# An attention kernel on eight Trainium2 cores: the context scales of four heads by one transposition of 32-fold written inverse sums, in place of four strip products

## The chip, the cores and the metric

One Trainium2 chip, all eight of its cores. The metric is the device time in microseconds (us) of the slowest core. The cores don't talk to each other: each computes 256 of the 4 x 512 rows of the result.

## The reference

For each of four batches of 512 tokens with 512 features (fp32):

- normalise x by rows, project to queries, keys and values, attend with 16 heads of 32 features and a mask, project, add to x;
- normalise, attend in the same way over a second sequence `ctx_2048`, project, add;
- normalise, a gelu layer 512 to 2048 to 512, add;
- one attention of a single head of 512 features over `ctx_2048` with weights of its own, projected, times alpha, added.

The part that matters here is the softmax of the first two attentions:

```python
scores = einsum('bhqd,bhkd->bhqk', q, k) / sqrt(HD)
scores = scores * mask - 10000.0 * (1.0 - mask)
probs = softmax(scores, axis=-1)
ctx = einsum('bhqk,bhkd->bhqd', probs, v)
```

The kernel divides by the sum of the exponentials after the product with the values: the context of a head is made with unnormalised exponentials, features on the partitions and tokens along the row, and then multiplied by one over the token's sum.

## The kernel before, in words

Each core has `R` = 256 rows in `QT` = 2 tiles of 128 tokens. Products that need fp32 accuracy are cut into a high and a low fp32r part and made of three passes. The two 16-head attentions run as 16 slots (`SLOTS`), numbered 0 to 15: for each of two attentions, two tiles of tokens and four groups of `GH` = 4 heads. The engines run streams of their own, with semaphores between them; the order in each stream is written out by hand, and unrelated products (projections for later stages, `filling`, L965 and L983) fill TensorE's gaps by the table `GAPS`. Unit u = 4s + j is head j of slot s.

In slot s the engines do this, in this order:

- TensorE (`pe`): fill; turn the probabilities of the previous slot's units 2 and 3 (`turn`, L1092, four 128x128 transpositions each; the first of the two waits for `ctx_done` of the slot before that); fill; turn unit 0; fill; turn unit 1; fill; `turn_scales(s - 1)` (L1101); `contexts(s - 1)` (L1114, 32-column strips); `scores_of_four(s + 1)` (L1078, 32-row strips), which waits until VectorE has added the mask term of all four units of slot s.
- ScalarE (`act`): copies of turned units to SBUF (`take`, L512), exponentials (`exponent`, L502), other roundings in fixed places (L461, L463, L479, L485), and near the slot's end `take_scales(s - 1)` (L521), which copies the scales from PSUM to `scaled` once the contexts are made.
- VectorE (`dve`): `apply_mask` of units 0 and 1 (L724), `add_away` 0 (L735), mask 2, add 1, then `invert(s - 1)` (L745), then what the slot has for `early` and `in_the_middle`, mask 3, add 2, add 3, what it has for `at_the_end`, and `scale_contexts(s - 1)` (L750). Among `early`, `in_the_middle` and `at_the_end` are `rest_of_rows` (L716, slots 6, 10, 14), `query_rows` (L666, slots 7, 11), `residual` and `moments` (L685 to L695, slots 5, 9, 13), `take_values` (L679), rests of keys (L650, L652) and `normalise` (L706, L710, slots 5, 9, 13).
- GpSimd: `cut_contexts` (L306, L308) cuts the scaled contexts in two parts, between roundings of weights.

Who reads the fixed pieces: `turn_queries(t)` (L1001) reads what `query_rows` wrote; `cross_q` (L983, first `ps<-w,xT`) waits for `rest_of_rows`; in slot 14 a product of `last_v` (L983) takes the bank that `rest_of_rows(2)` reads.

The inverse sums lie in `inv`, 128 tokens on the partitions by 4 heads, two buffers. The scales must lie like the contexts, with features on the partitions, 32 partitions to a head, so each of four fp32 products has one column of `inv` spread over 32 columns as its stationary operand and the identity as the moving one, and writes its strip of 32 partitions.

Slots begin, by the first mask on VectorE, at 41.96, 49.59, 58.13, 66.65, 75.76, 84.05, 93.43, 102.17, 110.98, 118.83, 129.22, 137.67, 146.53, 155.06, 164.42 and 173.45 us of the span.

Of the kernel before, what the change touches and what calls it, by code (L numbers as in the profile page):

```python
# [18 lines left out]
ALU = mybir.AluOpType  # L19
# [3 lines left out]
P = 128  # L23
B, S, H = 4, 512, 512
NH, HD = 16, 32
HALVES = CORES // B
R = S // HALVES
QT = R // P
KT = S // P
C = H // P  # L30
GH = P // HD
# [97 lines left out]
def ring_slot(n):  # L129
    return (n if n < ENC else n - 1) % W_SLOTS  # L130
# [9 lines left out]
def build(nc, a, out):  # L140
    with ExitStack() as ctx:
        def sb(name, shape, dt=F32):
            return ctx.enter_context(nc.sbuf_tensor(name, shape, dt))

        def sem(name):
            return ctx.enter_context(nc.semaphore(name))


        start = -(-nc.sbuf_base // ALIGN) * ALIGN
# [19 lines left out]
        ident = sb("ident", [P, P])  # L169
        scaled = sb("scaled", [P, 2, P])  # L170
        least = sb("least", [P, TILES])
        rowsum = sb("rowsum", [P, 2, GH])
        inv = sb("inv", [P, 2, GH])
        by = sb("by", [P, QT])
        stats = sb("stats", [P, KT, 6])
        mv = sb("mv", [P, KT, 2])
# [30 lines left out]
        scale_bank = ps[:, 4, 0:P]  # L207
# [20 lines left out]
        inv_done, scale_turned, scale_done = (sem(n) for n in ("inv_done", "scale_turned", "scale_done"))  # L228
# [4 lines left out]
        last_inv, by_done, stored = sem("last_inv"), sem("by_done"), sem("stored")  # L233

        column = lambda name, i: cols[:, COLUMN[name] + i:COLUMN[name] + i + 1]
# [409 lines left out]
        def _(dve):  # L645
# [93 lines left out]
            def invert(s):  # L739

                dve.wait_ge(probs, GH * (s + 1))
                if s >= 2:

                    dve.wait_ge(scale_turned, s - 1)
                dve.reciprocal(inv[:, s % 2], rowsum[:, s % 2]).then_inc(inv_done, 1)  # L745

            def scale_contexts(s):

# [116 lines left out]
            for s in range(SLOTS):  # L865
                u = s * GH
                apply_mask(u)
                apply_mask(u + 1)
                add_away(u)
                apply_mask(u + 2)  # L870
                add_away(u + 1)
                if s:
                    invert(s - 1)
                early(s)
                in_the_middle(s)
                apply_mask(u + 3)
                add_away(u + 2)
                add_away(u + 3)
                at_the_end(s)
                if s:  # L880
                    scale_contexts(s - 1)
            invert(SLOTS - 1)
            scale_contexts(SLOTS - 1)

# [37 lines left out]
                dve.tensor_tensor(last_pT[:, LO, :, tokens(t)], turn_bank(t).rearrange("p (k q) -> p k q", k=KT),  # L922
                                  last_pT[:, HI, :, tokens(t)].bitcast(F32), ALU.subtract).then_inc(last_lo, 1)
            dve.wait_ge(last_probs, QT)
            dve.reciprocal(inv[:, 0, 0:QT], rowsum[:, 0, 0:QT]).then_inc(last_inv, 1)
            dve.wait_ge(last_inv, 1)
            dve.tensor_scalar(by[:], inv[:, 0, 0:QT], column("alpha", 0), None, ALU.mult).then_inc(by_done, 1)
            for c in range(C):
                rest_of_product("last_ctx", c, R, queries[:, c, LO], queries[:, c, HI])
            dve.wait_ge(by_done, 1)  # L930
# [6 lines left out]
        def _(pe):  # L937
# [158 lines left out]
            def turn_scales(s):  # L1096

                pe.wait_ge(inv_done, s + 1)
                pe.wait_ge(taken, GH * (s + 1) + (1 if s + 1 < SLOTS else -1))
                for j in range(GH):  # L1100
                    mm = pe.matmul(scale_bank[j * HD:(j + 1) * HD, :], inv[:, s % 2, j:j + 1].broadcast_to([P, HD]),  # L1101
                                   ident[:], start=True, stop=True)
                mm.then_inc(scale_turned, 1)

            def contexts(s):

# [13 lines left out]
            for c in range(C):  # L1120
                for t in range(KT):
                    mm = pe.transpose(norm_bank(c)[:, t * P:(t + 1) * P], xh1[:, t, c * P:(c + 1) * P], ident[:])
                mm.then_inc(x_turned, 1)
            for i, (c, hl, r) in enumerate(PIECES):
# [4 lines left out]
                for g in range(G):  # L1129
                    mm = pe.matmul(work_bank("self_k", g), w[:, 0, hl, c, g * P:(g + 1) * P], xT1[:, r, c, :],  # L1130
                                   start=(i == 0), stop=(i == len(PIECES) - 1))
# [7 lines left out]
            for s in range(SLOTS):  # L1139
                u = s * GH  # L1140
                ahead, before_third, before_fourth, after_fourth = GAPS[s]
                fill(ahead)
                if s:
                    turn(u - 2)
                    turn(u - 1)
                fill(before_third)
                turn(u)
                fill(before_fourth)
                turn(u + 1)
                fill(after_fourth)  # L1150
                if s:
                    turn_scales(s - 1)
                    contexts(s - 1)
                if s + 1 < SLOTS:
                    scores_of_four(s + 1)
            turn(UNITS - 2)
            turn(UNITS - 1)
            all_of(rest)
            turn_scales(SLOTS - 1)
            contexts(SLOTS - 1)  # L1160
            all_of(rows_by_features("cross_out", 1, ctx_tile))
# [37 lines left out]
            for t, c in order:  # L1199
                pe.wait_ge(mlp_done, t + 1)  # L1200
                mm = pe.transpose(norm_bank(c)[:, t * P:(t + 1) * P], xr[:, t, c * P:(c + 1) * P], ident[:])
# [4 lines left out]
            for t in range(QT):  # L1206
                for i, (c, hl, r) in enumerate(PIECES):
                    if t == 0 and i % len(PASSES) == 0:

                        pe.wait_ge(ready, ready_upto("last_q", c))  # L1210
                    mm = pe.matmul(score_bank(t), queries[:, c, hl, t * P:(t + 1) * P], keys[SELF][:, c, r, :],  # L1211
                                   start=(i == 0), stop=(i == len(PIECES) - 1))
                mm.then_inc(last_scores, 1)
            for t in range(QT):
                pe.wait_ge(last_probs, t + 1)
                for k in range(KT):
                    mm = pe.transpose(turn_bank(t)[:, k * P:(k + 1) * P], tile[:, t, k * P:(k + 1) * P], ident[:])
# [5 lines left out]
            for c in range(C):  # L1223
                free_bank("last_ctx", c)

                for i, (k, hl, r) in enumerate(sorted(PIECES, key=lambda piece: piece[2])):
                    if c == 0 and (k, r) == (0, LO):
                        pe.wait_ge(last_lo, QT)
                    mm = pe.matmul(work_bank("last_ctx", c)[:, 0:R], keys[CROSS][:, k, hl, c * P:(c + 1) * P], last_pT[:, r, k, :],  # L1229
                                   start=(i == 0), stop=(i == len(PIECES) - 1))  # L1230
                mm.then_inc(made, 1)
            blk = BLOCKS.index("last_out")
            for n, (t, first, end) in enumerate(OUT_PARTS):
                free_bank("last_out", n)
                for i, (c, hl, r) in enumerate(PIECES):
                    if n == 0 and i % len(PASSES) == 0:
# [3 lines left out]
                    mm = pe.matmul(work_bank("last_out", n)[:, 0:end - first], ctx_tile(hl, c, t),  # L1240
                                   w[:, ring_slot(blk), r, c, first:end], start=(i == 0), stop=(i == len(PIECES) - 1))
# [53 lines left out]
```

## Time and profile before

| what | us |
|---|---|
| median of 3 runs (274.6 to 287.78) | 274.78 |
| the profiled execution, its own time | 274.49 |
| its span, slowest core (core 3) | 272.7 |
| spans of the eight cores | 269.4 to 272.7 |
| mean granted TensorE clock, dies | 0.991 and 0.994 |

The profile shows one execution on the slowest core. The span goes from the first to the last instruction; the execution's own time is 1.8 us more. Names of engines in the rows: PE is TensorE's matmul, PEld its weight load, DVE VectorE, ACT ScalarE, POOL GpSimd. Durations of neighbouring instructions on one engine overlap somewhat, since they are pipelined: what an instruction costs its engine is the distance between the starts.

### The profile page before, as it was taken

The numbers are of one execution on the slowest core, as the hardware profiler recorded it, in microseconds if no ns is written. First come the engines' busy times: TensorE is split into PE (matmuls) and PEld (weight loads), VectorE is DVE, ScalarE is ACT, GpSimd is POOL, SyncE is SP. The second block draws the span as 40 slices with busy tenths as digits, with TensorE's granted clock in tenths as the row PEclk, the third lists the DMA queues.
The fourth block names the chain that finished last, engine by engine and source line by source line (L and its number), as shares of the span: only waits on it lengthen the run. The fifth ranks groups of instructions, "written<-read, shape, count | busy, mean of one in ns | idle before, by whom it ended". The sixth has DMA issues, their size and how long they took to land.

```text
span 272.7 us, 5393 instructions; the slowest of 8 cores (269.4 to 272.7 us)
## 1 busy us (share of the span) xinstructions
PE 241.8 (89%) x2008; PEld 195.1 (72%) x2008; DVE 178.5 (65%) x395; ACT 156.4 (57%) x346; POOL 123.3 (45%) x183
## 2 busy tenths in 40 slices
PE   0099999999998999889999978888699999999996
PEld 0087987777666767656776756666598989979795
DVE  1679629866787968877896789735367749552422
ACT  2282667766966577686866666766244754562320
POOL 1099699972085300191865628622950522080000
PEclk9999999999999999999999999999689999999999
DMA  6964893356201301004504040040046364000002
GB/s 73 349 234 137 278 280 158 99 249 153 81 2 19 137 1 42 0 2 154 118 0 157 2 154 4 0 156 1 5 151 233 130 256 154 0 4 0 0 2 77
DMA packets 6074, 27.63 MB, mean 101 GB/s; under 512 B 800, under 2 KB 1056, under 8 KB 3360
## 3 DMA queue, kind: packets, MB, share of 16 engines
q1 hardware_dynamic: 6048, 27.28, 31.2%
q8 instruction: 16, 0.26, 0.4%
q14 instruction: 10, 0.08, 0.1%
HBM read 26.76 MB, written 0.52 MB: 100 GB/s over the span
## 4 chain that ended last, share of the span: by engine, by line
PE 68%; DVE 10%; ACT 9%; issue 7%; DMA 3%; POOL 1%; SPq 0%; DVEq 0%; ACTq 0%
PE ps L983 14%; PE ps L1174 9%; PE ps L965 9%; PE ps L1092 9%; PE ps L1185 8%; PE ps L1078 4%; ACT tile L502 4%; PE ps L1114 4%; DMA xr<-in_x 3%; PE ps L1229 2%; ACT pT L512 2%; PE ps L1240 2%; PE ps L1211 2%; DVE xT L855 2%; PE ps L1101 1%
## 5 line engine op out<-in xcount | busy, mean ns | idle before, releaser
L273 POOL TENSOR_TENSOR w<-staged,w 128x256 fp32r<-128x256 f32 x108 | 84.6, 811 | 48.9 <-ACT w L452 35.0
L512 ACT ACTIVATE pT<-ps 128x512 f32<-128x512 f32 x64 | 36.5, 596 | 38.4 <-PE ps L1092 38.2
L502 ACT ACTIVATE tile<-tile,least 128x512 f32<-128x512 f32 x64 | 45.9, 719 | 2.7 <-DVE least L735 2.5
L724 DVE SCALAR_TENSOR_TENSOR ps<-ps,mask 128x512 f32<-128x512 f32 x64 | 42.8, 692 | 4.1 <-PE ps L1078 4.0
L1092 PE MATMUL ps<-ident,tile 128*128 128x128 f32 x256 | 36.7, 276 | 6.5 <-ACT tile L502 5.1
L735 DVE CUSTOM_DVE_ANT_0 tile<-ps,away 128x512 f32<-128x512 f32 x64 | 42.4, 681 | 0.0
L1092 PEld LDWEIGHTS ps<-ident,tile 128*128 128x128 f32 x256 | 29.3, 140 | 17.8 <-ACT tile L502 13.4
L452 ACT ACTIVATE w<-staged 128x512 fp32r<-128x512 f32 x52 | 28.6, 622 | 5.3 <-DMA staged<-in_weights 2.8
L1174 PEld LDWEIGHTS ps<-xT,w 128*128 128x128 f32 x192 | 27.5, 211 | 2.9 <-DVE xT L716 1.8
L1174 PE MATMUL ps<-xT,w 128*128 128x256 f32 x192 | 28.0, 302 | 1.6 <-DVE xT L716 1.6
L983 PE MATMUL ps<-w,enc 128*128 128x512 f32 x96 | 28.4, 414 | 0.6 <-DVE xT L716 0.6
L306 POOL CAST queries<-scaled 128x128 fp32r<-128x128 f32 x15 | 4.3, 290 | 54.1 <-DVE scaled L750 54.1
L965 PE MATMUL ps<-enc,w 128*128 128x512 f32 x96 | 28.2, 416 | 0.0
L1185 PE MATMUL ps<-w,hT 128*128 128x512 f32 x96 | 24.4, 393 | 0.0
L829 DVE TENSOR_TENSOR w<-staged,w 128x512 fp32r<-128x512 f32 x26 | 20.9, 849 | 5.0 <-ACT w L452 4.9
L983 PEld LDWEIGHTS ps<-w,enc 128*128 128x128 f32 x96 | 16.4, 189 | 4.8 <-issue 1.8
L965 PEld LDWEIGHTS ps<-enc,w 128*128 128x128 f32 x96 | 16.4, 189 | 4.1 <-issue 1.5
L983 PE MATMUL ps<-w,xT 128*128 128x512 f32 x72 | 19.3, 404 | 0.0
L1185 PEld LDWEIGHTS ps<-w,hT 128*128 128x128 f32 x96 | 17.1, 189 | 2.9
L623 ACT ACTIVATE gel<-ps,cols 128x256 f32<-128x256 f32 x16 | 7.5, 471 | 20.3 <-PE ps L1174 20.3
L1114 PE MATMUL ps<-pT,values 128*32 128x128 f32 x512 | 16.9, 273 | 0.0
L1078 PE MATMUL ps<-keys,queries 32*128 32x512 f32 x192 | 15.5, 424 | 1.5 <-DVE least L735 1.0
(99 smaller groups left out, 348.4 us busy)
## 6 DMA issues: line engine op xcount, KB each, us to landing
staged<-in_weights SPq DMA_DIRECT2D x20, 1024.0 KB, 5.7
staged<-in_enc SPq DMA_DIRECT2D x1, 1024.0 KB, 6.9
bias_out<-in_rows SPq DMA_DIRECT2D x3, 256.0 KB, 5.4
xr<-in_x SPq DMA_DIRECT2D x2, 256.0 KB, 5.3
xh<-in_x SPq DMA_DIRECT2D x2, 256.0 KB, 7.7
bias_v<-in_rows SPq DMA_DIRECT2D x2, 256.0 KB, 10.1
mask<-in_mask_self SPq DMA_DIRECT2D x1, 512.0 KB, 7.8
norm_s<-in_rows SPq DMA_DIRECT2D x2, 256.0 KB, 6.5
```

Of the source, the lines that this page charges most:

```text
L273: last = pool.tensor_tensor(block_part(n, LO)[:, c, first:first + PIECE], staged[:, n % STAGES, c, first:first + PIECE], block_part(n, HI) ...
L452: act.activation(block_part(n, HI)[:, c], staged[:, n % STAGES, c], ACT.Copy).then_inc(w_hi[n], 1)
L502: act.activation(tile[:, u % TILES], tile[:, u % TILES], ACT.Exp, scale=-1.0, bias=least[:, u % TILES:u % TILES + 1], accum_out=rowsum[:, ...
L512: act.activation(pT[:, u % P_HEADS], turn_bank(u).rearrange("p (k q) -> p k q", k=KT), ACT.Copy)\
L724: dve.scalar_tensor_tensor(score_bank(u), score_bank(u), -float(HD) ** -0.5, mask[:, t], ALU.mult, ALU.mult).then_inc(masked, 1)
L735: dve.tensor_tensor_reduce(out=tile[:, u % TILES], in0=score_bank(u), in1=away[:, t], scale=1.0, scalar=3.0e38, op0=ALU.add, op1=ALU.min, ...
L965: mm = pe.matmul(work_bank(name, g)[:, 0:n], w[:, ring_slot(blk), hl, c, g * P:(g + 1) * P], moving[:, r, c, :], start=(i == 0), stop=(i = ...
L983: mm = pe.matmul(work_bank(name, t), stationary(hl, c, t), w[:, ring_slot(blk), r, c, :], start=(i == 0), stop=(i == len(PIECES) - 1))
L1092: mm = pe.transpose(turn_bank(u)[:, k * P:(k + 1) * P], tile[:, u % TILES, k * P:(k + 1) * P], ident[:])
L1114: mm = pe.matmul(ctx_bank[j * HD:(j + 1) * HD, :], values[which][:, k, h * HD:(h + 1) * HD], pT[:, (GH * s + j) % P_HEADS, k, :], start=(k ...
L1174: mm = pe.matmul(work_bank("hidden", m)[:, 0:R], w[:, ring_slot(blk), hl, c, m % G * P:(m % G + 1) * P], xT2[:, r, c, :], start=(i == 0), ...
L1185: mm = pe.matmul(mlp_bank(t), hT[:, m % HIDDEN, hl, t * P:(t + 1) * P], w[:, ring_slot(blk), r, k, :], start=(m == 0 and (hl, r) == PASSES ...
```

## The change

`inv` becomes 128 tokens by 4 heads by 32 copies, in one buffer. The reciprocal reads each of the four sums 32 times and writes 128 elements to a partition in place of 4. One fp32 transposition of the full 128x128 takes the place of the four strip products. With one buffer, `invert(s)` waits for the transposition of slot s - 1, where it waited for that of s - 2. The single reciprocal of the last attention gets a tile of its own.

```diff
-        inv = sb("inv", [P, 2, GH])
+        inv = sb("inv", [P, GH, HD])
+        last_by = sb("last_by", [P, QT])
...
                 dve.wait_ge(probs, GH * (s + 1))
-                if s >= 2:
-                    dve.wait_ge(scale_turned, s - 1)
-                dve.reciprocal(inv[:, s % 2], rowsum[:, s % 2]).then_inc(inv_done, 1)
+                if s:
+                    dve.wait_ge(scale_turned, s)
+                dve.reciprocal(inv[:], rowsum[:, s % 2, :, None].broadcast_to([P, GH, HD])).then_inc(inv_done, 1)
...
-            dve.reciprocal(inv[:, 0, 0:QT], rowsum[:, 0, 0:QT]).then_inc(last_inv, 1)
+            dve.reciprocal(last_by[:], rowsum[:, 0, 0:QT]).then_inc(last_inv, 1)
             dve.wait_ge(last_inv, 1)
-            dve.tensor_scalar(by[:], inv[:, 0, 0:QT], column("alpha", 0), None, ALU.mult).then_inc(by_done, 1)
+            dve.tensor_scalar(by[:], last_by[:], column("alpha", 0), None, ALU.mult).then_inc(by_done, 1)
...
                 pe.wait_ge(inv_done, s + 1)
                 pe.wait_ge(taken, GH * (s + 1) + (1 if s + 1 < SLOTS else -1))
-                for j in range(GH):
-                    mm = pe.matmul(scale_bank[j * HD:(j + 1) * HD, :], inv[:, s % 2, j:j + 1].broadcast_to([P, HD]),
-                                   ident[:], start=True, stop=True)
-                mm.then_inc(scale_turned, 1)
+                pe.transpose(scale_bank, inv.rearrange("p j d -> p (j d)"), ident[:]).then_inc(scale_turned, 1)
```

## Rows read from the trace of the kernel before

**Rows 1.** The page, busy time of the engines: us, share, instructions.

```profile
PE 241.8 (89%) x2008; PEld 195.1 (72%) x2008; DVE 178.5 (65%) x395; ACT 156.4 (57%) x346; POOL 123.3 (45%) x183
```

**Rows 2.** The page, chain that ended last, shares of the span by engine.

```profile
PE 68%; DVE 10%; ACT 9%; issue 7%; DMA 3%; POOL 1%; SPq 0%; DVEq 0%; ACTq 0%
```

**Rows 3.** Timeline of TensorE, slots 6, 7 and 15: start, length, engine, line.

```profile
99.93 0.42 PE L1101 MATMUL ps<-ident,inv 128*32 128x128 f32 x8
100.17 1.06 PE L1114 MATMUL ps<-pT,values 128*32 128x128 f32 x32
...
106.29 0.60 PE L1001 MATMUL ps<-ident,xh 128*128 128x128 f32 x4
106.72 0.60 PE L1092 MATMUL ps<-ident,tile 128*128 128x128 f32 x4
107.08 1.41 PE L983 MATMUL ps<-w,enc 128*128 128x512 f32 x5
...
183.24 0.42 PE L1101 MATMUL ps<-ident,inv 128*32 128x128 f32 x8
```

**Rows 4.** Lines L745 and L925, the two widths of reciprocal: ns min/median/max.

```profile
L745 DVE RECIPROCAL inv<-rowsum x16: 167/173/174, 52.6 to 181.1; 128x4 f32<-128x4 f32 x16
L925 DVE RECIPROCAL inv<-rowsum x1: 153/153/153, 259.0 to 259.0; 128x2 f32<-128x2 f32 x1
```

**Rows 5.** Timeline of VectorE: distances between starts, slots 1 and 5.

```profile
52.61 0.17 DVE L745 RECIPROCAL inv<-rowsum 128x4 f32<-128x4 f32 x1
52.70 0.67 DVE L724 SCALAR_TENSOR_TENSOR ps<-ps,mask 128x512 f32<-128x512 f32 x1
...
88.80 0.15 DVE L695 TENSOR_SCALAR std<-mv 128x1 f32<-128x1 f32 x1
88.87 0.69 DVE L724 SCALAR_TENSOR_TENSOR ps<-ps,mask 128x512 f32<-128x512 f32 x1
```

**Rows 6.** Groups of VectorE: busy, mean ns, idle time before them and its releaser.

```profile
L750 DVE TENSOR_TENSOR scaled<-ps,scaled 128x128 f32<-128x128 f32 x16 | 4.6, 290 | 17.7 <-ACT scaled L521 17.7
```

**Rows 7.** Timeline of VectorE, slots 5 to 14.

```profile
92.88 0.28 DVE L750 TENSOR_TENSOR scaled<-ps,scaled 128x128 f32<-128x128 f32 x1
93.43 1.29 DVE L724 SCALAR_TENSOR_TENSOR ps<-ps,mask 128x512 f32<-128x512 f32 x2 [0.26 <-PE ps L1078]
...
97.05 0.69 DVE L716 TENSOR_TENSOR xT<-ps,xT 128x512 fp32r<-128x512 f32 x1 [0.43 <-ACT xT L479]
...
105.28 0.66 DVE L666 TENSOR_TENSOR xh<-ps,bias_q 128x512 f32<-128x512 f32 x1
...
124.85 0.08 DVE L735 DVE_READ_ACCUMULATOR2_ANT least<- 128x1 f32 x1
...
132.23 0.17 DVE L745 RECIPROCAL inv<-rowsum 128x4 f32<-128x4 f32 x1
132.53 0.69 DVE L716 TENSOR_TENSOR xT<-ps,xT 128x512 fp32r<-128x512 f32 x1
...
159.21 0.69 DVE L685 TENSOR_TENSOR xr<-ps,xr 128x512 f32<-128x512 f32 x1 [0.96 <-PE ps L983]
...
167.73 0.69 DVE L716 TENSOR_TENSOR xT<-ps,xT 128x512 fp32r<-128x512 f32 x1
```

**Rows 8.** Timeline of TensorE, readers of what L716 frees, slots 6, 10, 14.

```profile
98.01 0.39 PE L983 MATMUL ps<-w,xT 128*128 128x512 f32 x1
...
133.49 0.39 PE L983 MATMUL ps<-w,xT 128*128 128x512 f32 x1
...
168.47 1.20 PE L983 MATMUL ps<-w,enc 128*128 128x512 f32 x4 [0.55 <-DVE xT L716]
```

**Rows 9.** Timeline of ScalarE, exponentials of unit 2 and copies of scales.

```profile
81.25 0.71 ACT L502 ACTIVATE tile<-tile,least 128x512 f32<-128x512 f32 x1
...
83.17 0.28 ACT L521 ACTIVATE scaled<-ps 128x128 f32<-128x128 f32 x1 [0.41 <-PE ps L1114]
...
125.64 0.71 ACT L502 ACTIVATE tile<-tile,least 128x512 f32<-128x512 f32 x1
```

## The prediction

> **What bounds the kernel now.** I read the page from the top. The busy times [rows 1] show TensorE at 89% of the span and VectorE at 65%; that alone would say that work taken off TensorE counts and work added to VectorE is free. The chain that ended last [rows 2] agrees for the whole span (68% TensorE) but has 10% VectorE and 9% ScalarE in it, and these lie almost all in the 16 attention slots (42 to 184 us), which are the only place that the change touches. So I read the timeline of the slots, engine by engine. In a slot of 8 to 9 us the usual ring is: scores on TensorE, three fill products, the turns of the last slot's units, their copies and the exponential on ScalarE, turn 0, fill, turn 1, fill, scales, contexts, next scores. The scales are on this ring. The reciprocal is not: it stands in VectorE's stream in front of whatever the slot keeps in its middle, and what it delays is that.
>
> **TensorE, what is removed and added.** The four strip products make eight records; they begin at 99.93 and the contexts at 100.17, so they cost the ring 0.24 us [rows 3]. The new transposition is of the same form as the four of L1092, which take 0.36 us from start to start (106.72 to 107.08), 0.09 us each [rows 3]. Weights of the strips can't be loaded under a full-array product without a small gap: that gap now stands behind the transposition instead of ahead of it, and I take it as the same. Bounds: 0.24 - 0.09 = 0.15 gained per slot at best; at worst the transposition must run out wholly before a strip starts, and one then costs what a group of four needs beyond its three distances, 0.60 - 3 x 0.09 = 0.33 [rows 3], a loss of 0.09. I take 0.14 gained, since the change of form is there before as well.
>
> That gain is had only in slots whose end is set by TensorE. By the waits at the slots' ends I count slots 1 to 4, 6, 10, 12 and 14 and the closing pair after slot 15: nine. In the others, scores or the next mask come later for another reason (in slots 7 and 11 the rest of the queries, in 13 VectorE's add, in 5, 8, 9 and 15 VectorE's or ScalarE's own stream). 9 x 0.14 = 1.3 us gained.
>
> **VectorE, the price of one wide reciprocal.** Nothing in the trace is a reciprocal of 128 elements. Lower bound: it goes like the other 128-element instruction, L750, at 290 ns [rows 6], 0.12 more than the 173 of now [rows 4]. But the two widths that are there differ by more than such a rate gives: 128x4 takes 173 ns (167 at the least) and 128x2 153 [rows 4], 10 ns an element, where L716 goes through 512 elements in 0.69 us [rows 7], at the most 1.35 ns each. Carried on, 124 more elements at 10 ns are 1.24 us, the upper bound. The distances to the next start say less: 0.09 us behind the reciprocal of four and 0.07 behind a one-element instruction [rows 5], so 6.7 ns an element, or 0.83 us. Both are small differences of short instructions, but all 16 records agree on the side. I take 1.0 us added per reciprocal, between 0.83 and 1.24.
>
> The Trainium skill has a rule that speaks against this change: "VectorE: DVE Perf Modes", in the section on the 8-slice pipeline in each mode, says that the reciprocal is an iterated hardware divide with a repeat count of 8. If this means eight cycles an element at the stated 0.96 GHz, the estimate is 8.3 ns an element and 1.03 us for 124 of them, and the sum below would be 0.3 us higher; the rate of the rows brackets it. If the repeats were pipelined, the lower bound would hold and the sum would be that of the first rival.
>
> **What lies beside it.** VectorE waits 17.7 us in all ahead of L750, in 13 of the slots, for ScalarE's copy of the scales [rows 6]. That pays for VectorE's own time, but it stands at the end of the slot, behind mask 3, add 2 and add 3, and these are followed by ScalarE's exponentials of units 2 and 3 and by its copy of the scales. So I go through the slots with 1.0 us put in after the reciprocal and ask who is late.
>
> - Slots 1, 2, 3, 12: nothing. In 1 and 3 the exponential of unit 2 comes behind copies and key roundings on ScalarE; in 2 and 12 VectorE waited for a rounding right behind the reciprocal, 0.52 and 0.44 us, in the way that slot 6 shows it [rows 7].
> - Slot 4: add 2 is through at 80.73 and its exponential starts at 81.25 (0.52 spare); ScalarE then waits 0.41 for the contexts [rows 9]. Late: 0.07.
> - Slots 5 and 6: VectorE goes through from the reciprocal to L750 at 92.88 with no wait, and the next mask has 0.26 to spare [rows 7], so slot 6 starts 0.74 late there. Its own reciprocal adds 1.0, less the 0.43 that L716 waited [rows 7]: L716 is 1.31 late, ends at 99.05, and the product at 98.01 which reads it [rows 8] had 0.27 to spare. Late: 1.04.
> - Slots 7 and 11: L666 follows the reciprocal directly (105.28, to 105.94 [rows 7]), and L1001 reads it at 106.29 [rows 3]: 0.35 spare. Late: 0.65 each, 1.3.
> - Slots 8, 9, 15: add 2 against its exponential, in slot 9 124.93 against 125.64 [rows 7, 9], 0.71 spare; in the same pair of slots 8 and 15 0.90 and 0.76 are spare. From there ScalarE runs without a wait to the copy of the scales, and VectorE or the next turn waits for that. Late: 0.10 + 0.29 + 0.24 = 0.63.
> - Slot 10: L716 starts at 132.53, of which 0.13 is waiting; 0.87 late, 0.27 spare at 133.49 [rows 7, 8]. Late: 0.60.
> - Slot 13: L685 waited 0.96 for TensorE behind the reciprocal [rows 7], so it is covered. Late: 0.
> - Slot 14: L716 at 167.73 again with 0.13 waiting [rows 7], and TensorE already stands waiting for it, 0.55 us [rows 8]. Late: 0.87.
>
> Sum: 0.07 + 1.04 + 1.3 + 0.63 + 0.60 + 0.87 = 4.5 us.
>
> **The new wait.** `invert(s)` now waits for the transposition of slot s - 1. TensorE issues it ahead of the scores of slot s + 1, and VectorE has masked two units of those scores before it comes to the reciprocal. So the wait is always met: 0 us, nothing queued behind it. For the last, `invert(15)` at 181.1 [rows 4], it is a transposition that the contexts and two turns already follow, also met; the wide reciprocal then ends at about 182.4, ahead of the last scales at 183.24 [rows 3], so its 1.0 us is free too. GpSimd's part shifts with L750. The reciprocal of the last attention keeps its width: 0. No DMA is touched.
>
> **The sum.** 4.5 - 1.3 = 3.2 us longer. On the profiled execution's own time, 274.49, that is 277.7; on the median of the runs, 274.78, which lies 0.3 above it, 278.0. I forecast 278.0 us, 1.2% slower. A measurement of this kernel can tell about 2% (5.5 us) from no change, so this counts as the same.
>
> **Rivals.**
>
> 1. *The reciprocal streams at the rate of the other instructions* (0.12 us added). Then nothing above is late but in slots 5, 6 and 14 (some 0.3 us in all), and TensorE's gain comes through in up to 13 slots, 1.8 us: 274.8 - 1.5 = 273.3 us. For it: TensorE leads the chain, and the 10 ns rest on two instruction widths. Against it: sixteen records of 128x4 at 167 ns or more and none near 155. Chance 0.15.
> 2. *VectorE becomes the engine that bounds the slots, from slot 5 on.* The spare times that I subtract are differences to ScalarE and TensorE events which move themselves; once a slot starts late on VectorE (as slot 6 does), its wait ahead of L750 is used up and each later reciprocal is paid for in full: 11 x 1.0 with the upper price 1.24 in reach, less 1.3: 9.7 us, 284.5 us (12.3 and 287.1 at the upper price). For it: slots 5, 9 and 13 have no spare time on VectorE at their ends. Against it: the 17.7 us of waiting stand in 13 slots, 1.4 each, which is more than 1.0. It decides from the point where VectorE's work in a slot passes the ring's 8.5 us. Chance 0.12.
> 3. *The transposition gains nothing on TensorE*, since the change of array form behind such a short product costs what the four strips did; 4.5 us lost, 0 gained: 279.3 us. For it: the bound of 0.33 us above. Against it: the gap ahead of the strips is already paid now. Chance 0.13.
>
> The forecast has 0.6. Its own range is 276.3 to 279.5: 0.83 us a reciprocal takes about 1.5 off the nine places that pay, 1.24 adds about 2.2 less what the waits still absorb. The range that should hold the time 8 times in 10 goes from 273.6 to 281.5: it takes in rival 3 and part of rival 1, and leaves rival 2 out. Slower by over 2% (above 280.3) comes from rival 2 and the upper ends of the forecast and of rival 3: 0.17. Faster by over 2% (below 269.3) would need more than the whole of the strips' 16 x 0.24 = 3.8 us: 0.02. Within 2%: 0.81.
>
> **What would show it.** Right: L745 as 128x128 at 1.1 to 1.4 us; the distance from the transposition's start to the contexts at about 0.1; L716 in slots 6, 10 and 14 and L666 in slots 7 and 11 later against their slot's start by 0.6 to 1.0 us, with a wait of TensorE for them; VectorE's total wait ahead of L750 down from 17.7 to some 5 us; slots 1 to 3 shorter by 0.1 each. Wrong: L745 under 0.5 us (rival 1); slots 7 to 15 each longer by 1 us with no wait left ahead of L750 (rival 2); the distance to the contexts at 0.24 or more (rival 3). The forecast as a whole is wrong if the slots' span, 42 to 184 us, changes by less than 1 or more than 6 us.

## The result, and the profile after

The ratio of the changed kernel to the one before is 1.0093, with a 95% interval of 1.0063 to 1.0122: slower by some 2.5 us, forecast was 3.2. This ratio rests on three runs of the changed kernel. The profiled execution took 277.10 us (before: 274.49), its span is 275.3 us on the slowest core. The plain median of the seven runs, 285.79 us, can't be set beside that of before, since more than half of them were disturbed; the ratio leaves such runs out.

The page after, busy times, to be read beside [rows 1], and the chain by engine, beside [rows 2]:

```profile
PE 240.9 (88%) x1896; PEld 192.8 (70%) x1896; DVE 189.4 (69%) x395; ACT 156.6 (57%) x346; POOL 123.3 (45%) x183
...
PE 57%; DVE 10%; ACT 9%; issue 9%; DMA 7%; POOL 7%; SPq 0%; DVEq 0%; ACTq 0%; POOLq 0%
```

The chain has more DMA and GpSimd in it than before, 7% each for 3% and 1%; almost all of both lies ahead of 41.4 us, before the slots, and says nothing of the change. TensorE has 112 records fewer (128 of strips out, 16 transpositions in) and is busy 0.9 us less; VectorE is busy 10.9 us more with as many instructions. The lines of the two instructions, ns min/median/max, and the group of the scaling with its wait:

```profile
L746 DVE RECIPROCAL inv<-rowsum x16: 944/948/949, 53.8 to 183.9; 128x128 f32<-128x128 f32 x16
```

```profile
L1101 PE MATMUL ps<-ident,inv x16: 270/270/272, 57.0 to 185.9; 128*128 128x128 f32 x16
```

```profile
L751 DVE TENSOR_TENSOR scaled<-ps,scaled 128x128 f32<-128x128 f32 x16 | 4.6, 290 | 12.8 <-ACT scaled L522 12.8
```

The reciprocal takes 948 ns in place of 173 [rows 4]. VectorE's wait ahead of the scaling went from 17.7 us [rows 6] to 12.8: only 4.9 of the added 12 us were hidden there. Now TensorE at the places that the prediction named (timeline: start, length, engine, line; in brackets the idle time before it and its releaser):

```profile
99.07 0.47 PE L984 MATMUL ps<-w,xT 128*128 128x512 f32 x1 [0.17 <-DVE xT L717]
99.38 0.60 PE L1093 MATMUL ps<-ident,tile 128*128 128x128 f32 x4
99.73 1.41 PE L984 MATMUL ps<-w,xT 128*128 128x512 f32 x5
100.98 0.27 PE L1101 MATMUL ps<-ident,inv 128*128 128x128 f32 x1
101.18 1.08 PE L1112 MATMUL ps<-pT,values 128*32 128x128 f32 x32
102.19 0.97 PE L1079 MATMUL ps<-keys,queries 32*128 32x512 f32 x12
...
107.79 0.66 PE L1002 MATMUL ps<-ident,xh 128*128 128x128 f32 x4 [0.30 <-DVE xh L667]
...
135.44 0.47 PE L984 MATMUL ps<-w,xT 128*128 128x512 f32 x1 [0.21 <-DVE xT L717]
...
144.16 0.66 PE L1002 MATMUL ps<-ident,xh 128*128 128x128 f32 x4 [0.31 <-DVE xh L667]
...
171.31 1.19 PE L984 MATMUL ps<-w,enc 128*128 128x512 f32 x4 [1.05 <-DVE xT L717]
```

All five readers of L717 and L667 now wait; the one in slot 14 did so before, for 0.55 us [rows 8], and now waits 1.05. The cause stands in VectorE's stream, in slots 6 and 7:

```profile
97.48 0.95 DVE L746 RECIPROCAL inv<-rowsum 128x128 f32<-128x128 f32 x1
98.34 0.63 DVE L717 TENSOR_TENSOR xT<-ps,xT 128x512 fp32r<-128x512 f32 x1
...
106.24 0.95 DVE L746 RECIPROCAL inv<-rowsum 128x128 f32<-128x128 f32 x1
107.11 0.63 DVE L667 TENSOR_TENSOR xh<-ps,bias_q 128x512 f32<-128x512 f32 x1
```

The reciprocal holds its engine for 0.86 us (97.48 to 98.34), 0.77 more than the 0.09 of before [rows 5].

**A better measure than the time.** A slot has the same length to 0.06 us on all eight cores of a traced execution (two kernels, named below, are exceptions), while the time of the slowest core also carries the arrival of the weights ahead of the slots. So I read the length of each slot as the distance between first masks on VectorE, and the stage as the distance from the first mask of slot 1 to the start of the last contexts; the stage agrees to 0.2 us between cores. On core 6: 133.81 us before, 135.25 after. The change costs the slots 1.44 us. The rest of the 2.6 us by which the span of core 3 grew (272.7 to 275.3) lies ahead of slot 1. There ScalarE waited for weights, and slot 0 took 8.86 us in place of 7.63:

```profile
41.43 2.20 ACT L453 ACTIVATE w<-staged 128x512 fp32r<-128x512 f32 x4 [1.19 <-DMA staged<-in_weights]
```

The kernel before has the same wait on another core, core 6, where slot 0 took 8.82 us:

```profile
40.70 2.19 ACT L452 ACTIVATE w<-staged 128x512 fp32r<-128x512 f32 x4 [1.27 <-DMA staged<-in_weights]
```

### The profile page after: what moved, and what is told of

It is laid out like the page before. It is cut to its first block, busy times and chain, and to the rows that moved or that the text cites. A ratio compares the mean times of both kernels' runs of the same rounds, so it can differ in the third digit from the quotient of the medians.

```text
span 275.3 us, 5170 instructions; the slowest of 8 cores (270.3 to 275.3 us)
## 1 busy us (share of the span) xinstructions
PE 240.9 (88%) x1896; PEld 192.8 (70%) x1896; DVE 189.4 (69%) x395; ACT 156.6 (57%) x346; POOL 123.3 (45%) x183
## 4 chain that ended last, share of the span: by engine, by line
PE 57%; DVE 10%; ACT 9%; issue 9%; DMA 7%; POOL 7%; SPq 0%; DVEq 0%; ACTq 0%; POOLq 0%
PE ps L1172 9%; PE ps L984 9%; PE ps L1183 8%; PE ps L1093 8%; PE ps L966 7%; POOL w L274 6%; DMA staged<-in_weights 4%; ACT tile L503 4%; PE ps L1079 4%; PE ps L1112 4%; DMA xh<-in_x 3%; PE ps L1227 2%; PE ps L1238 2%; ACT pT L513 2%; PE ps L1209 2%
```

## The experiments

Slot lengths in us, core 6. The slots left out (1, 2, 3, 9, 12, 13, 15) differ by 0.15 or less from the kernel before, but for the double width and the move behind the middle in all slots, of which the text tells. "Stage" is slot 1 to the start of the last contexts. A kernel with "one run" has one traced execution and no ratio. The ratio is that of the time to the kernel before.

| kernel | 4 | 5 | 6 | 7 | 8 | 10 | 11 | 14 | stage | ratio (95%) |
|---|---|---|---|---|---|---|---|---|---|---|
| before | 8.28 | 9.37 | 8.75 | 8.82 | 7.83 | 8.43 | 8.85 | 9.02 | 133.81 | 1 |
| the change | 8.18 | 9.63 | 8.74 | 9.33 | 7.78 | 8.79 | 9.37 | 9.43 | 135.25 | 1.0093 (1.0063 to 1.0122) |
| again | 8.18 | 9.63 | 8.74 | 9.32 | 7.81 | 8.80 | 9.38 | 9.42 | 135.32 | 1.0046 (1.0026 to 1.0065) |
| wide reciprocal, strips | 8.30 | 9.63 | 8.85 | 9.32 | 7.86 | 8.89 | 9.37 | 9.52 | 136.33 | 1.0080 (1.0048 to 1.0111) |
| two wide buffers | 8.18 | 9.63 | 8.76 | 9.32 | 7.79 | 8.79 | 9.37 | 9.46 | 135.31 | one run |
| double width | 8.47 | 10.43 | 9.54 | 10.13 | 8.47 | 9.61 | 10.17 | 10.25 | 144.31 | one run |
| behind the middle | 8.18 | 9.69 | 8.33 | 8.93 | 7.78 | 8.49 | 8.96 | 8.93 | 134.35 | 1.0026 (0.9998 to 1.0054) |
| the same, five slots | 8.19 | 9.63 | 8.36 | 8.94 | 7.77 | 8.49 | 8.97 | 8.93 | 133.27 | 0.9980 (0.9957 to 1.0002) |
| narrow, copy by VectorE | 8.18 | 9.26 | 8.62 | 8.88 | 7.78 | 8.58 | 8.91 | 9.23 | 133.37 | 0.9979 (0.9955 to 1.0004) |
| narrow, copy by ScalarE | 8.18 | 9.26 | 8.63 | 8.82 | 8.02 | 8.36 | 8.87 | 8.92 | 133.01 | 0.9962 (0.9944 to 0.9979) |
| the same, slot 8 by VectorE | 8.18 | 9.25 | 8.62 | 8.80 | 7.79 | 8.37 | 8.85 | 8.93 | 132.75 | 0.9967 (0.9947 to 0.9987) |
| transposition twice | 8.28 | 9.36 | 8.74 | 8.83 | 8.14 | 8.45 | 8.86 | 9.03 | 134.03 | one run |

**Half of the change: the wide reciprocal with strips.**

```diff
-                pe.transpose(scale_bank, inv.rearrange("p j d -> p (j d)"), ident[:]).then_inc(scale_turned, 1)
+                for j in range(GH):
+                    mm = pe.matmul(scale_bank[j * HD:(j + 1) * HD, :], inv[:, j], ident[:], start=True, stop=True)
+                mm.then_inc(scale_turned, 1)
```

> Half of the change: the 128x128 reciprocal stays, four strip products read its copies as before. Measure beside the time: from the first to the last reciprocal of the slots, 128.45 us before and 130.0 us after the change on all eight cores. Theory A (the wide reciprocal costs VectorE 0.77 us a slot and is paid in slots 5 to 7, 10, 11 and 14 alone; the transposition gives 0.11 us back in the others): the give-back is gone, so 131.0 to 131.4 us between the reciprocals, ratio to before 1.011 to 1.015. Rival B (the loss is the transposition's or the single buffer's, the reciprocal is hidden): 130 us or less. Slots 1 to 4 as long as before the change, 8.5 us each where it was 8.5.

Measured: 130.91 us between the reciprocals, 0.1 below what I expected, stage 136.33, slots 1 to 4 as before. So the wide reciprocal alone costs 136.33 - 133.81 = 2.52 us and the transposition gives 136.33 - 135.25 = 1.08 back. The ratio, 1.0080, is below the 1.011 expected: I had added the missing give-back to the first ratio, which is itself too high by what lay ahead of the slots. Rival B is out.

**Is the rest of the 2.5 us the change's?** The changed kernel once more, on the chip of three of the others.

> The changed kernel itself, beside the others on one chip. Theory G (of the 2.5 us by which the changed kernel was slower only the 1.45 us of the slots are the change's, the rest lay ahead of slot 1 in the waits for weights and is chance): ratio 1.004 to 1.008. Rival H (the rest is the change's too): 1.009 to 1.012.

Measured: 1.0046, stage 135.32. 1.5 us of 274 are 0.55%, within the interval; the first interval (from 1.0063) holds a cost which this one hardly does. This ratio rests on ten runs of the changed kernel. The stage is the same in both to 0.07 us, so what differs is outside it. Rival H (1.009 or more) is out. That the rest is chance in the arrival of weights is what the traces suggest, since the same wait stands in the kernel before on core 6; how often it falls on the slowest core they don't show.

**The new wait.** Two wide buffers and the wait of before.

```diff
-        inv = sb("inv", [P, GH, HD])
+        inv = sb("inv", [P, 2, GH, HD])
...
-                if s:
-                    dve.wait_ge(scale_turned, s)
+                if s >= 2:
+                    dve.wait_ge(scale_turned, s - 1)
```

> The changed kernel with two wide buffers and the wait of before (for the scales of s - 2). Theory A (the new wait is always met): 135.2 to 135.3 us from slot 1 to the last contexts and every slot as in the changed kernel within 0.03 us. Rival F (the single buffer makes VectorE wait for TensorE): 134.8 us or less.

Measured: 135.31, every slot as in the changed kernel. The wait costs nothing, as forecast.

**Twice the price.** 64 copies of each sum in a tile of twice the width; the transposition reads the first half, the second is read by nobody.

```diff
-                dve.reciprocal(inv[:], rowsum[:, s % 2, :, None].broadcast_to([P, GH, HD])).then_inc(inv_done, 1)
+                dve.reciprocal(inv[:], rowsum[:, None, s % 2, :, None].broadcast_to([P, 2, GH, HD])).then_inc(inv_done, 1)
```

> The changed kernel with 64 copies of each inverse sum written in place of 32 (the second half is read by nobody). Theory A with a rate of 6.2 ns an element: the reciprocal takes 0.95 + 128 x 0.00625 = 1.75 us. The extra 1.57 us over the narrow one are then more than VectorE's wait ahead of the scaling in most slots (17.7 us in 13 slots, 1.4 each), so slots 1 to 4, 8, 9, 12, 13 and 15 begin to pay as well: 7 to 11 us more than the changed kernel, 137 to 141 us between the reciprocals. Rival D (only the five places pay, at 0.8 us more each): 134 us.

```profile
L746 DVE RECIPROCAL inv<-rowsum 128x256 f32<-128x256 f32 x16 | 28.0, 1748 | 0.0
```

(1748 - 948) / 128 = 6.25 ns an element, and the line through both goes on to 173 ns at four elements ((948 - 173) / 124 = 6.25). The stage is 9.1 us longer than after the change: slots 5, 6, 7, 9, 10, 11, 14 and 15 pay the whole further 0.80 each, slots 3, 4, 8, 12 and 13 begin to pay (0.56, 0.29, 0.69, 0.53 and 0.47). Slots 1 and 2, of which I had expected the same, pay 0 and 0.1. So it is the outcome of the prediction's second rival, nearly every slot paying, and it needs twice the price. It isn't the mechanism of that rival, a VectorE with no wait left: ahead of the scaling it still waits 12.1 us (10.4 on core 6), where it waited 12.8 after the change.

```profile
L751 DVE TENSOR_TENSOR scaled<-ps,scaled 128x128 f32<-128x128 f32 x16 | 4.6, 290 | 12.1 <-ACT scaled L522 12.1
```

Rival D is out. On cores 2, 3 and 5 of this run the granted clock fell in the stage, which took 145.9 to 146.6 us there; the comparison stands on core 6.

**The place of the reciprocal.** First behind `early` and `in_the_middle` in all slots, then in slots 6, 7, 10, 11 and 14 alone.

```diff
-                if s:
+                if s and s not in (6, 7, 10, 11, 14):
                     invert(s - 1)
                 early(s)
                 in_the_middle(s)
+                if s in (6, 7, 10, 11, 14):
+                    invert(s - 1)
```

> The changed kernel with the reciprocal issued behind the work in the middle of the slot (rest of rows, query rows, residual, values), not ahead of it. Theory A (what is paid is the delay of the instructions that TensorE waits for, L717 in slots 6, 10, 14 and L667 in slots 7 and 11): these slots lose nothing any more, 128.0 to 128.8 us from the first to the last reciprocal (the reciprocals themselves are moved by the same amount in both, but for the last), ratio 0.997 to 1.003. Rival C (VectorE's total work sets the slots, wherever the reciprocal stands): stays at 130 us, ratio 1.009.

> The changed kernel with the wide reciprocal behind the middle work in slots 6, 7, 10, 11 and 14 alone. Theory A (these five pay for the delay of L717 and L667, the others don't gain from a move): slots 6, 7, 10, 11, 14 shorten by 0.3 to 0.5 us each, the rest stay within 0.05 us: 133.1 to 133.6 us, ratio 0.997 to 1.001. Rival C (VectorE's total work): 135.2 us.

Measured: 134.35 and 133.27. All five slots shorten by 0.3 to 0.5 us, to within 0.12 of the length of before or below it, though VectorE does the same work: rival C is out, and what was paid there is the delay of L717 and L667. Slot 5, where the first of the two moves the reciprocal as well, takes 9.69 us with the move, 9.63 without and 9.37 before the change: its 0.25 us is VectorE's own stream, which has no wait left at that slot's end. Moved everywhere, it came out at 129.1 us between the reciprocals on cores 0 and 6, not at 128.0 to 128.8, because I had not asked who waits for the reciprocal itself. In slot 13 it now stands behind a residual and its moments, and TensorE's transposition waits (rows of the kernel with the move in all slots, TensorE):

```profile
157.90 0.94 PE L984 MATMUL ps<-w,enc 128*128 128x512 f32 x3
160.10 0.33 PE L1101 MATMUL ps<-ident,inv 128*128 128x128 f32 x1 [1.25 <-DVE inv L746]
160.35 1.08 PE L1112 MATMUL ps<-pT,values 128*32 128x128 f32 x32
```

Slot 13 takes 9.92 us there, 9.34 in the changed kernel, and slot 12 8.80 for 8.43, where the reciprocal had lain in the wait for a rounding. The ratio of this kernel, 1.0026, is no clean measure of the move. On cores 1 and 3 of the traced execution slot 14 took 10.24 and 10.29 us, on the others 8.94. In the rows of that stretch for core 1 and core 0 (busy time of TensorE first; the last three figures are the granted clock, the DMA share and GB/s) the clock is 0.83 and 1.00 in the mean:

```profile
160.00:170.00 10.00, 8.93 (x70) 6.44 (x60) 8.44 (x20) 5.49 (x14) 5.94 (x9) 0.83 0.01 2
160.00:170.00 10.00, 7.57 (x75) 5.10 (x74) 9.68 (x21) 5.86 (x14) 4.96 (x8) 1.00 0.23 94
```

Cores 1 and 3 had the lower level, 1.2 GHz, for a part of it. On core 3 the wait of 1.25 us in the rows above lies ahead of that; whether it is the cause isn't shown, since the other six cores run the same program and kept 2.4 GHz.

**Four reciprocals, 32 copies otherwise.** The reciprocal of 128x4 into a tile `narrow`, and one copy of it 32 times into `inv`: by VectorE right behind it, or by ScalarE ahead of its copy of turned unit 1, or by ScalarE except in slot 8. The diff is that of ScalarE's copies. It leaves out the place of `spread` in ScalarE's stream and the reciprocal's own wait, which is now for the copy of slot s - 2. In VectorE's version `narrow` has one buffer and `dve.tensor_copy` into `inv` follows the reciprocal.

```diff
-                dve.reciprocal(inv[:], rowsum[:, s % 2, :, None].broadcast_to([P, GH, HD])).then_inc(inv_done, 1)
+                dve.reciprocal(narrow[:, s % 2], rowsum[:, s % 2]).then_inc(inv_done, 1)
...
+            def spread(s):
+                act.wait_ge(inv_done, s + 1)
+                if s:
+                    act.wait_ge(scale_turned, s)
+                act.activation(inv[:], narrow[:, s % 2, :, None].broadcast_to([P, GH, HD]), ACT.Copy).then_inc(spread_done, 1)
...
-                pe.wait_ge(inv_done, s + 1)
+                pe.wait_ge(spread_done, s + 1)
```

> The changed kernel with the four reciprocals taken once and the 32 copies made by a cast of VectorE (128x128 written, 128x4 read 32 times). Theory A: VectorE's extra is a short copy of 128 elements and a wait for the reciprocal, 0.25 to 0.4 us in place of 0.77, which fits into most spare times (0.27 to 0.35 us in slots 6, 7, 10, 11; 0 in 14): 127.3 to 128.0 us between the reciprocals and the ratio 0.993 to 0.998. Rival B (the transposition or the single buffer costs the time): 129.5 us or more.

> Narrow reciprocal on VectorE as before the change, the 32 copies made by one ScalarE instruction ahead of its copy of turned unit 1 (where it waited 0.3 to 0.8 us for TensorE before the change), and the transposition. Measure: from the first mask of slot 1 to the contexts of slot 15, 133.83 us before, 135.25 after the change, 136.35 with the wide reciprocal and strips. Theory A (the transposition by itself gives 0.11 us in the slots that TensorE ends, the wide reciprocal is the whole of the loss): 132.4 to 132.9 us, ratio 0.992 to 0.997. Rival E (ScalarE is on the ring, its 0.3 us are paid): 134 us or more, ratio above 1.

Measured: 128.1 us between the reciprocals and 133.37 for the stage with VectorE's copy, 0.1 above what I expected; 133.01 with ScalarE's. Both stages are shorter than before the change. Of the times, 0.9962 is clear of no change and 0.9979 (to 1.0004) isn't. VectorE's copy, and what it costs there (timeline of VectorE, slot 6, core 3):

```profile
93.76 0.17 DVE L748 RECIPROCAL narrow<-rowsum 128x4 f32<-128x4 f32 x1
93.97 0.23 DVE L750 COPY inv<-narrow 128x128 f32<-128x128 f32 x1
94.35 0.69 DVE L719 TENSOR_TENSOR xT<-ps,xT 128x512 fp32r<-128x512 f32 x1 [0.15 <-ACT xT L482]
```

Here the copy is a quarter of the wide reciprocal and leaves L719 waiting for ScalarE as before. It isn't always so. Ten of the 16 copies on core 3 take 0.23 us, the other six 0.32 to 0.77 (slots 2, 9, 10, 12, 14 and the last). Slot 10 of the same core:

```profile
129.31 0.73 POOL L276 TENSOR_TENSOR w<-staged,w 128x256 fp32r<-128x256 f32 x1
129.68 0.45 DVE L750 COPY inv<-narrow 128x128 f32<-128x128 f32 x1
```

Each of the six starts while an instruction of GpSimd runs, and ends 0.08 to 0.09 us after that one has ended. None of the ten starts more than 0.1 us ahead of such an end. So the copy is held by GpSimd. The 16 wide reciprocals of the changed kernel, six of which start beside the same kind of instruction, all take 944 to 949 ns. Slots 10 and 14 are two of these places, and they are the ones where VectorE's version is longest against ScalarE's (8.58 for 8.36, 9.23 for 8.92).

ScalarE's version missed its expected 132.4 to 132.9 by 0.1. The table shows where: slot 8, 8.02 for 7.78. ScalarE's timeline there (core 3) has no idle time between the two copies of turned units:

```profile
113.60 0.59 ACT L515 ACTIVATE pT<-ps 128x512 f32<-128x512 f32 x1
114.08 1.15 ACT L455 ACTIVATE w<-staged 128x512 fp32r<-128x512 f32 x2
115.13 0.30 ACT L523 ACTIVATE inv<-narrow 128x128 f32<-128x128 f32 x1
115.33 0.59 ACT L515 ACTIVATE pT<-ps 128x512 f32<-128x512 f32 x1
```

> The kernel with ScalarE's copies, but in slot 8, where ScalarE never waits between the two copies of turned units, the 32 copies are made by VectorE right behind the narrow reciprocal. Theory A: slot 8 goes from 8.02 back to 7.8 us, all others stay: 132.7 to 132.9 us from slot 1 to the last contexts (133.0 with ScalarE alone), ratio 0.993 to 0.997. Rival: slot 8 stays at 8.0, since the copy is then late on VectorE.

Measured: slot 8 back at 7.79, stage 132.75, the shortest of all. The ratio, 0.9967, can't be told from 0.9962; the gain is seen in the stage alone: 0.26 us on core 6, 0.16 in the mean of the eight cores.

**TensorE's term alone.** On the version with ScalarE's copies, the transposition is issued twice.

> The kernel with ScalarE's copies, each transposition of the scales issued twice. Prices TensorE's term alone. Theory A (a transposition costs the distance of 0.09 to 0.11 us and the gap ahead of the strips is there anyway): slots 1 to 4, 6, 10, 12, 14 and the closing longer by 0.1 each, slots 7, 8, 9, 11 and 13 by 0 to 0.1: 133.9 to 134.4 us. Rival I (each full-array transposition in front of strips costs its whole 0.27 us): 135.4 us or more.

```profile
97.56 0.27 PE L1113 MATMUL ps<-ident,inv 128*128 128x128 f32 x1
97.66 0.27 PE L1114 MATMUL ps<-ident,inv 128*128 128x128 f32 x1
97.86 1.08 PE L1125 MATMUL ps<-pT,values 128*32 128x128 f32 x32
```

The second one costs 0.11 us from start to start, and 1.02 us in the stage (134.03 for 133.01). From the last of them to the strips it is 0.20 us, with one or with two: 0.11 for the transposition and some 0.09 for the change to strips, paid once. Rival I is out. Two transpositions make slots 1 to 6 as long as the four strips did, to 0.03 us, so the strips with the change to them ahead cost the same as two transpositions with the change behind.

## Why the prediction was right, and where it was off

**The mechanism and the side.** More is paid on VectorE than is gained on TensorE, because the reciprocal stands ahead of instructions that TensorE waits for. The run with half the change shows that the whole cost is the reciprocal's; the runs with the moved reciprocal show that 1.98 of the 2.52 us are paid for its place in five slots, and not for the work. The 0.25 us of slot 5 and the 0.1 of slot 9 stay wherever it stands; in slot 5 VectorE has no wait left ahead of the next mask.

**VectorE's price was mis-sized.** I took 1.0 us, between 0.83 and 1.24; it is 0.77, below my range. The step that was wrong is the slope from two short reciprocals: 10 ns an element from 128x2 and 128x4 [rows 4], where the rate is 6.25. The line through 948 and 1748 ns gives 173 at four elements and some 160 at two; the instruction of two took 153, and these 7 ns made 10 out of 6.25. The distances between starts [rows 5] gave 6.7 and were nearer; they were the better of the two rows, since they leave out what the record of one instruction overlaps with the next.

The Trainium skill's repeat count of 8 ("VectorE: DVE Perf Modes", the 8-slice pipeline in each mode), read as eight cycles of 0.96 GHz an element, gave 8.3 ns. The measurement decides: 6.25 ns, which are six such cycles. With the Trainium skill's word that the divide is iterated the trace agrees in so far as 6.25 ns is several times the 1.35 ns of L716 at the most.

**The places were right, their sizes follow from the price.** Late by slot, forecast at 1.0, the same sums with 0.77 put in, and measured (wide reciprocal with strips less before, core 0, us):

| slot | forecast | with 0.77 | measured |
|---|---|---|---|
| 4 | 0.07 | 0 | 0 |
| 5 and 6 | 1.04 | 0.58 | 0.37 |
| 7 | 0.65 | 0.42 | 0.51 |
| 8, 9, 15 | 0.63 | 0.07 | 0.14 |
| 10 | 0.60 | 0.37 | 0.44 |
| 11 | 0.65 | 0.42 | 0.52 |
| 14 | 0.87 | 0.64 | 0.52 |
| 1, 2, 3, 12, 13 | 0 | 0 | 0.04 |
| sum | 4.5 | 2.5 | 2.5 |

The spare times read off the trace hold to 0.12 us, but for slots 5 and 6, and the sum of 2.5 comes out exactly only because its errors cancel, 0.33 us in sum each way. In slot 5 I had misread VectorE as going through without a wait. Two rows, before the change and after it, show 0.15 us of waiting ahead of L679 that took up a part of the delay:

```profile
90.68 0.08 DVE L735 DVE_READ_ACCUMULATOR2_ANT least<- 128x1 f32 x1
90.83 0.69 DVE L679 TENSOR_TENSOR values<-ps,bias_v 128x512 f32<-128x512 f32 x1
...
92.21 0.09 DVE L736 DVE_READ_ACCUMULATOR2_ANT least<- 128x1 f32 x1
92.21 0.69 DVE L680 TENSOR_TENSOR values<-ps,bias_v 128x512 f32<-128x512 f32 x1
```

And the spare time ahead of the next mask was 0.34 us by the distance between starts (0.55 before, 0.21 after), not the 0.26 that the row gives as idle.

**TensorE's term.** Forecast 9 x 0.14 = 1.3 us, measured 1.08: 0.07 to 0.13 us in ten slots. At the place itself 0.14 was nearly right. The last full-array product starts 0.56 us ahead of the contexts before (99.61, contexts at 100.17) and 0.43 ahead of them after (100.75 and 101.18):

```profile
99.61 0.39 PE L983 MATMUL ps<-w,xT 128*128 128x512 f32 x1
...
100.75 0.39 PE L984 MATMUL ps<-w,xT 128*128 128x512 f32 x1
```

The gap did move as forecast: the strips start 0.32 us after that product and the transposition 0.23, and behind the transposition the change to strips makes 0.20 out of the 0.09 that I had given as the sign. Of the 0.13 gained, 0.02 goes again between the contexts and the next scores, 0.99 us apart before and 1.01 after in slots 1 to 4 and 12; why is open. Slot 8 gains too, which I had not counted.

**The sum.** Forecast 3.2 us, the slots show 1.44 (2.52 - 1.08). The measured ratio of the first runs, 1.0093, lies nearer to the forecast than the mechanism does; the second set says 1.0046. The agreement of 2.5 with 3.2 us is in part the share outside the slots, which I did not forecast: luck. With 1.44 us alone the time would be 276.2, just under the forecast's own range from 276.3. That lower end was also set too low by its own working, since 278.0 - 1.5 is 276.5.

**The new wait** was rightly put at nothing. The first rival (a streaming reciprocal) fell with the 948 ns, the third (no gain on TensorE) with the 1.08 us. Slots 1 to 3 became shorter by 0.1 each, as forecast, and L717 and L667 came 0.57 to 0.77 us later in their slots, but only 0.25 later in slot 6. Three signs of the forecast were wrong. The reciprocal took 0.95 us and not 1.1 to 1.4, the transposition and the contexts are 0.20 us apart and not 0.1, and the wait ahead of the scaling, which I put at some 5 us, fell to 12.8 only, since a delay that TensorE shares moves the scaling too.

## What to carry to other kernels

An engine's idle time hides added work only if it lies between that work and the next instruction that another engine waits for: look at what stands directly behind the added instruction in its stream, and at who reads that. Copies should be made by a copy: take an expensive function once for each value and spread the result, by an engine that waits at that place. Before giving a copy to VectorE, look at what GpSimd runs at that time. Measure an effect of 1 us in a repeating stage by the stage's own period, when the whole time varies by 1 to 2 us; here a slot was good to 0.06 us and the stage to 0.2, wherever the granted clock was the same.

## What the hardware showed that I had not expected

- The reciprocal of VectorE takes 6.25 ns for each element of a partition, at 4, 128 and 256 elements (173, 948, 1748 ns), also when it reads the same element again. A copy of 128 elements with such a reading pattern takes 0.30 us on ScalarE and 0.23 on VectorE.
- That copy on VectorE took 0.32 to 0.77 us in six of 16 cases, in each of which an instruction of GpSimd ran when it started; it ended 0.08 to 0.09 us after that one. The wide reciprocal was not held in this way (944 to 949 ns).
- One full fp32 transposition of 128x128 costs TensorE 0.11 us ahead of another one, and the change from the full array to strips of 32 columns some 0.09 more, whether one or two short transpositions stand ahead of it.
